# A macaron layer (FFN, S4 convolution, FFN): GpSimd makes the S4 sums and the row split, z in other slots, another order at the end

**Profile.** How to read it: one execution, slowest core, us unless ns; L and a number is a source line. 1 busy time by engine, 2 the same in 40 slices (tenths; PEclk the granted TensorE clock), 3 DMA queues, 4 the chain that set the end, 5 groups by cost and what they waited for, 6 DMA issues and landing times.

```text
span 567.0 us, 12679 instructions
## 1 busy us (share of the span) xinstructions
PE 554.5 (98%) x4814; PEld 449.9 (79%) x4814; DVE 426.4 (75%) x830; ACT 312.9 (55%) x773; POOL 257.3 (45%) x272
## 2 busy tenths in 40 slices
PE   8999999999899899999999999999999999999997
PEld 8644778887688777888778887788877888788975
DVE  5789979997899957888569885798835987455544
ACT  5678425863278631687316873178731676246621
POOL 4379713663037740368403783037830475215510
PEclk9999999999999999999999999999999999999999
DMA  8995521008000691002900029000482003440002
GB/s 266 340 290 194 98 48 25 2 1 136 16 1 2 40 176 27 4 2 29 181 16 2 1 38 172 16 2 1 48 163 62 29 2 53 89 158 1 2 0 76
DMA packets 91417, 39.78 MB, mean 70 GB/s; under 512 B 79740, under 2 KB 85501, under 8 KB 91357
## 3 DMA queue, kind: packets, MB, share of 16 engines
q1 hardware_dynamic: 90461, 38.71, 31.8%
q10 hardware_dynamic: 896, 0.27, 0.2%
HBM read 15.64 MB, written 4.19 MB: 35 GB/s over the span
## 4 chain that ended last, share of the span: by engine, by line
PE 66%; DVE 1%; issue 0%
PE banks L1598 31%; PE banks L1517 23%; PE banks L1560 5%; PE banks L1742 5%; PE banks L1469 2%; PE banks L1537 1%; PE banks L1528 0%; DVE zs L954 0%; DVE X L1078 0%; DVE banks L1036 0%; DVE X L1084 0%; DVE banks L1043 0%; DVE work L1073 0%; DVE work L1022 0%
## 5 line engine op out<-in xcount | busy, mean ns | idle before, releaser
L1598 PE MATMUL banks<-xT,w 128*128 128x256 f16 (+1 forms) x2156 | 260.7, 273 | 3.2 <-DVE work L1022 3.0
L1598 PEld LDWEIGHTS banks<-xT,w 128*128 128x128 f16 (+1 forms) x2156 | 212.3, 100 | 28.5 <-DVE work L1022 4.8
L1517 PE MATMUL banks<-dw,hT 128*128 128x256 f16 (+3 forms) x1408 | 184.0, 286 | 0.0
L1517 PEld LDWEIGHTS banks<-dw,hT 128*128 128x128 f16 (+1 forms) x1408 | 135.4, 98 | 33.7 <-DVE work L1051 0.3
L1022 DVE SCALAR_TENSOR_TENSOR work<-banks,work 128x512 f32<-128x512 f32 (+1 forms) x88 | 60.6, 689 | 46.5 <-PE banks L1560 26.3
L582 POOL TENSOR_SCALAR hT<-work 128x512 f16<-128x512 f32 x70 | 43.9, 627 | 95.4 <-DVE work L1022 95.3
L585 POOL TENSOR_TENSOR hT<-work,hT 128x512 f16<-128x512 f32 x70 | 82.7, 1182 | 5.9
L592 POOL TENSOR_TENSOR z<-zs,z 128x1024 f16<-128x1024 f32 (+1 forms) x28 | 55.8, 2001 | 14.6 <-ACT z L751 14.4
L1036 DVE SCALAR_TENSOR_TENSOR banks<-banks,scales,work 128x512 f32<-128x512 f32 (+1 forms) x77 | 57.7, 750 | 1.0 <-PE banks L1598 0.7
L1043 DVE SCALAR_TENSOR_TENSOR banks<-banks,scales,work 128x512 f32<-128x512 f32 (+1 forms) x77 | 57.7, 750 | 0.2 <-ACT work L818 0.2
L507 POOL TENSOR_TENSOR rstd<-veps,minus_half 128x1 f32<-128x1 f32 x32 | 20.8, 655 | 77.0 <-DVE veps L923 76.8
(11 more groups left out here) (194 smaller groups left out, 696.4 us busy)
## 6 DMA issues: line engine op xcount, KB each, us to landing
out_x<-X SPq DMA_DIRECT2D x15, 256.0 KB, 2.8
X<-in_x SPq DMA_DIRECT2D x1, 2048.0 KB, 10.6
ring<-in_gate_q_t SPq DMA_DIRECT2D x2, 768.0 KB, 10.1
hT<-in_up_q_t SPq DMA_DIRECT2D x2, 768.0 KB, 11.9
X<-in_b SPq DMA_DIRECT2D x2, 560.0 KB, 11.6
X<-in_x SPq DMA_DIRECT2D x1, 1024.0 KB, 13.5
ring<-in_down_q_t SPq DMA_DIRECT2D x1, 1024.0 KB, 12.7
X<-in_x SPq DMA_DIRECT2D x3, 256.0 KB, 4.9
```

The source lines that it names most:

```text
L1517: last = mm(acc(j)[:, 1 - c, 0:width], hT[0:rows[m], m, a, j * P:(j + 1) * P], dw[0:rows[m], m, src], start=(m == 0 and a == 0), stop=(m = ...
L1598: last = mm(dst[0:r, 0:HH], w[:, blocks + k, cols], xT[:, a, 2 * op + k, :], start=(first and k == 0 and a == 0), stop=(k == 1 and a == 1) ...
```

**Timings so far.**

| | us |
|---|---|
| median of three runs | 568.9 (568.78 to 569.53) |
| the profiled execution's own time | 568.82 |
| its span in the profile | 567.0 |
| TensorE (PE) busy | 554.5 (98%) |
| VectorE (DVE) busy | 426.4 (75%) |
| ScalarE (ACT) busy | 312.9 (55%) |
| GpSimd (POOL) busy | 257.3 (45%) |
| granted TensorE clock | 9 of 9 in all 40 slices |

**Task.**

```python
def _L0_ffn_ref(x, gate_q, ..., down_B):          # H = 512, I = 1376, R = 32
    def _qlinear(x, q, scale, A, Bm):
        w = (q.astype(jnp.float32) - Q_ZERO) * (scale * Q_STEP)[:, None]
        y = jnp.einsum('bsh,oh->bso', x, w)
        return y + LR_SCALE * (x @ A @ Bm)
    g = _qlinear(x, gate_q, gate_scale, gate_A, gate_B)
    u = _qlinear(x, up_q, up_scale, up_A, up_B)
    h = jax.nn.silu(g) * u
    return _qlinear(h, down_q, down_scale, down_A, down_B)
...
def _s4_kernel(Lambda, p, q, B, Ct, step, L):     # 64 states, L = 512
    Omega = jnp.exp(-2j * jnp.pi * (jnp.arange(L) / L))
    g = 2.0 / step * ((1.0 - Omega) / (1.0 + Omega))
    c = 2.0 / (1.0 + Omega)
    denom = g[:, None] - Lambda[None, :]
    cauchy = lambda v: (v[None, :] / denom).sum(-1)
    ...
    at_roots = c * (k00 - k01 * (1.0 / (1.0 + k11)) * k10)
    return jnp.fft.ifft(at_roots, L).real
...
x = L0_attn_u                                      # (2, 1024, 512)
x = x + 0.5 * _L0_ffn_ref(_layernorm(x), ...)
x = x + _L0_attn_ref(_layernorm(x), ...)           # causal convolution with the S4 kernel, + D * u
x = x + 0.5 * _L0_ffn_ref(_layernorm(x), ...)
```

**Change tried.** GpSimd gets `s4_sums`, in three parts after its `h_split` of blocks 0 to 2 in tile 1, and `s4_row_split`, at the end of its tile 1. VectorE's `s4_row_join` and `s4_row_scale` stand together behind `down_add(n, 1)`. The z step's second half is spread: one of its two applications in each of slots 7 and 8, the differences in slot 9, the fourth term and the sums in slot 10; ScalarE copies all four of its parts ahead of the last silu. In the last sub-tile, the low rank addition comes between the two halves in another place, the transpose stands after 4 blocks instead of 5 and the low rank product after 8 instead of 10, and the last half store is cut in two, by SyncE's and ScalarE's queues. At the start, one VectorE operation stands earlier.

```diff
+            def s4_product(o, ar, ai, br, bi):
+                pool.tensor_tensor(sw[:, 0, :], ar, br, ALU.mult)
+                pool.tensor_tensor(sw[:, 1, :], ai, bi, ALU.mult)
+                pool.tensor_tensor(sw[:, 2, :], ar, bi, ALU.mult)
+                link(pool.tensor_tensor(sw[:, 3, :], ai, br, ALU.mult))
+                pool.tensor_tensor(cw[:, o, :], sw[:, 0, :], sw[:, 1, :], ALU.subtract)
+                link(pool.tensor_tensor(cw[:, o + 1, :], sw[:, 2, :], sw[:, 3, :], ALU.add))
+            def s4_sums(part):
+                if part == 0:
...
+                    link(pool.tensor_scalar(opk[:, 1, 2:4], opk[:, 1, 2:4], -1.0, None, ALU.mult))
+                    s4_product(0, cs[:, :, 1], cs[:, :, 5], cs[:, :, 2], cs[:, :, 6])
+                elif part == 1:
+                    s4_product(2, opk[:, 0, :], opk[:, 1, :], cw[:, 0, :], cw[:, 1, :])
+                else:
+                    s4_product(4, opk[:, 0, :], opk[:, 1, :], cs[:, :, 3], cs[:, :, 7])
+                    pool.tensor_scalar(cw[:, 4, :], cw[:, 4, :], 1.0, None, ALU.add).then_inc(s_sums, 1)
+            def s4_row_split():
+                pool.wait_ge(s_rscale, 1)
+                link(pool.tensor_scalar(k_row, k_row, k_row_scale[:, 2:3], None, ALU.mult))
+                pool.tensor_scalar(k_pad[:, 0, P:P + L], k_row, 1.0, 0.0, ALU.mult, ALU.add).then_inc(s_pad, 1)
+                pool.wait_ge(s_pad, 2)
+                pool.tensor_tensor(k_pad[:, 1, P:P + L], k_row, k_pad[:, 0, P:P + L], ALU.subtract).then_inc(s_pad, 1)
...
                 for m in range(M - 1):
                     h_split(n, m)
+                    if n == S4_TILE and m < 3:
+                        s4_sums(m)
...
+                if n == S4_TILE:
+                    s4_row_split()
...
                 if more and n >= FAST:
-                    for i in range(4 if s4 else 2):
+                    for i in range(4):
                         z_high(n + 1, 1, i)
                 (gate_silu if n < FAST else sum_silu)(n, M - 1)
                 h_high(n, M - 1)
-                if more and not s4:
+                if n + 1 == FAST:
                     for i in (2, 3):
                         z_high(n + 1, 1, i)
...
+            act.wait_ge(f.x_out, 2 * SUBS + 1)
+            act.dma_start(out_v[P // 2:P, SUBS - 1:SUBS, 0:HH], X[P // 2:P, SUBS - 1:SUBS, 0:HH]).then_inc(s_out, 16)
...
-                elif m in (2, 8):
-                    z_apply(n, m // 8)
-                elif m in (3, 9):
-                    z_differences(n, m // 9)
+                elif m == 2:
+                    z_apply(n, 0)
+                elif m == 3:
+                    z_differences(n, 0)
+                    z_fourth(n, 0)
                 elif m == 4:
                     z_sums(n, 0)
-                elif m == (M - 1 if n - 1 == S4_TILE else M):
+                elif m in (7, 8):
+                    z_apply(n, 1, m - 5)
+                elif m == 9:
+                    z_differences(n, 1)
+                elif m == 10:
+                    z_fourth(n, 1)
                     z_sums(n, 1)
...
                 scale(1)
+                add(1).then_inc(f.dsum, 1)
                 dve.wait_ge(f.dl_mm, k + 1)
+                dve.wait_ge(f.dsum, k + 1)
                 V.scalar_tensor_tensor(X[:, s, :], aux[:, :], 0.5 * LR_SCALE / B_SCALE, X[:, s, :], ALU.mult, ALU.add)\
-                    .then_inc(f.dsum, 1)
-                dve.wait_ge(f.dsum, k + 1)
-                add(1, n * 2 + 2)
+                    .then_inc(f.x_out, 1)
                 dve.wait_ge(f.d_mm[1], n * 2 + 2)
                 scale(0)
-                add(0, n * 2 + 3)
+                dve.wait_ge(f.x_out, SUBS + s + 1)
+                add(0).then_inc(f.x_out, 1)
...
-                    if m == 7 and n == S4_TILE:
-                        s4_sums(0)
-                    if m == 7 and n == S4_TILE + 1:
-                        s4_row_split()
...
-                if s4:
-                    s4_sums(1)
-                elif stats_of is not None:
+                if stats_of is not None and not s4:
                     conv_stats(stats_of, 0)
...
                 if s4:
-                    s4_sums(2)
                     s4_roots(0)
...
+                down_add(n, 1)
                 if s4:
                     s4_row_join()
-                down_add(n, 1)
+                    s4_row_scale()
...
-                if s4:
-                    s4_row_scale()
                 down_read(n, 2)
                 down_add(n, 2)
...
             x_stats(0)
+            ln_scale(0, 0)
             x_stats(1)
-            ln_scale(0, 0)
+            ln_low(0, 0)
             x_stats(2)
-            ln_low(0, 0)
             ln_scale(0, 1)
...
                 if not more:
-                    down_pass(n, 3, 1, range(0, M // 2))
+                    down_pass(n, 3, 1, range(0, M // 2 - 1))
                     pd_transpose(n, 3)
-                    down_pass(n, 3, 1, range(M // 2, M - 1))
+                    down_pass(n, 3, 1, range(M // 2 - 1, M - 3))
                     down_low(n, 3)
-                    down_pass(n, 3, 1, range(M - 1, M))
+                    down_pass(n, 3, 1, range(M - 3, M))
                     return
```

More of the change, by code:

```diff
@@ L155, in s4_macaron @@
         fold = sb("fold", [P, 6, 2])
+        sw = sb("sw", [P, 4, KH])
         d_first = sb("d_first", [1, 1])
@@ L273, in s4_macaron @@
         s_cread = sem("s4_cauchy_copied")
+        s_sums = sem("s4_sums_ready")
         s_fold = sem("s4_coefficients_folded")
+        s_rscale = sem("s4_kernel_row_scale_ready")
         s_row = sem("s4_kernel_row_mm")
@@ L447, in stores @@
                     for i, cols in enumerate((slice(HH, H), slice(0, HH)) if s == SUBS - 1 else (slice(0, H),)):
+                        at = slice(0, P // 2 if i else P)
                         sp.wait_ge(f.x_out, SUBS + s + 1 + i)
-                        sp.dma_start(out_v[:, s:s + 1, cols], X[:, s:s + 1, cols]).then_inc(s_out, 16)
+                        sp.dma_start(out_v[at, s:s + 1, cols], X[at, s:s + 1, cols]).then_inc(s_out, 16)
             for n in range(N2):
@@ L485, in _ @@
             stores(N2 - 1)
-            sp.wait_ge(s_out, 16 * (SUBS + 1))
+            sp.wait_ge(s_out, 16 * (SUBS + 2))
         @block_.gpsimd
@@ L560, in s4_resolvents @@
                                        apart(dsq[:, 1, :]), ALU.mult).then_inc(s_res, 1)
+            def s4_product(o, ar, ai, br, bi):
[7 more added lines that the diff above has]
+                if part == 0:
+                    pool.wait_ge(s_opk, 144)
+                    pool.wait_ge(s_cread, 1)
+                    link(pool.tensor_scalar(opk[:, 1, 2:4], opk[:, 1, 2:4], -1.0, None, ALU.mult))
[11 more added lines that the diff above has]
+                pool.tensor_tensor(k_pad[:, 1, P:P + L], k_row, k_pad[:, 0, P:P + L], ALU.subtract).then_inc(s_pad, 1)
             def conv_rstds(c):
@@ L944, in x_out, with z_apply @@
                     .then_inc(f.xT0[j], 1)
-            def z_apply(n, j):
+            def z_apply(n, j, *groups):
                 q = 2 * (n - FAST) + j
                 after(dve, f.zq_lo, 2 * q - 1)
-                for i, ops in ((2 * j, slice(B11, B21 + 1)), (2 * j + 1, slice(0, 2))):
+                for i in groups or (2 * j, 2 * j + 1):
+                    ops = (slice(B11, B21 + 1), slice(0, 2))[i % 2]
                     k, s = n * TS + i, (n * TS + sub(n, i)) % SUBS
@@ L963, in z_differences, with z_fourth @@
                     .then_inc(f.z_d, 1)
+            def z_fourth(n, j):
+                q = 2 * (n - FAST) + j
                 dve.wait_ge(f.z_d, q + 1)
@@ L1074, in scale, with add @@
                         .then_inc(f.d_read[1], 1)
-                def add(c, reads):
-                    dve.wait_ge(f.d_read[1], reads)
-                    V.tensor_tensor(X[:, s, at[c]], X[:, s, at[c]], dtmp[:, 1, at[c]], ALU.add).then_inc(f.x_out, 1)
+                def add(c):
+                    dve.wait_ge(f.d_read[1], n * 2 + 3 - c)
+                    return V.tensor_tensor(X[:, s, at[c]], X[:, s, at[c]], dtmp[:, 1, at[c]], ALU.add)
                 dve.wait_ge(f.pd_mm, k + 1)
@@ L1120, in plain_blocks @@
                         z_differences(1, m // 9)
+                        z_fourth(1, m // 9)
                     if m in (5, 10):
@@ L1316, in s4_cauchy_copy @@
                               bank[7][:, 0:8 * KH].rearrange("p (k h c) -> p h k c", k=2, h=2)).then_inc(s_cread, 1)
[L1318 to L1328, removed]
             def s4_roots(part):
                 if part == 0:
+                    dve.wait_ge(s_sums, 1)
                     V.tensor_tensor(cw[:, 6, :], cw[:, 4, :], cw[:, 4, :], ALU.mult)
@@ L1385, in s4_row_scale @@
                 link(V.tensor_scalar(k_row_scale[:, 1:2], k_row_scale[:, 0:1], 1e-30, 2.0 ** -13, ALU.max, ALU.mult))
[L1386 to L1392, removed]
```

(1 more changed line is left out.)

**Estimate beforehand.** TensorE was taken as the bound, busy 554.5 of 567.0 us, so only its idle time could be won. 568.9 - 4.8 (stalls) - 0.7 (end) + 0.3 (collisions) = 563.7 us, range 562.8 to 565.4.

**Outcome.** Run time went down by 1.2%.

The changed kernel takes 562.01 us (median of four runs, 561.85 to 562.32), the kernel before 568.84 us beside it (four runs, 568.61 to 569.53): 6.83 us less, a ratio of 0.9877 with a 95% interval of 0.9862 to 0.9893. The span of the profiled execution went from 567.0 to 560.2 us.

What follows compares the result with a forecast made beforehand.

Steps and rivals of the forecast that it cites:

- GpSimd's room for the work: GpSimd waits idle 1.4 to 1.7 us in most slots, so it can take the sums and the row split.
- all four stalls: TensorE idle at 117.0, 148.0, 185.3 and 189.5 us (1.12, 1.73, 1.66, 0.27), where VectorE carries S4 work; all go, -4.8 us.
- 1.8 us of z work: Slot 10 alone overflows VectorE's some 1.4 us free in a slot; down passes cover it.
- The end: After the last matmul only a scaling and half-column addition remain; VectorE ends near 564.2 instead of 564.87, -0.6 to -0.7 us.
- The split of the last half store over two queues: At the kernel's end, the store over two queues gives perhaps 0.1 us more.
- 0.3 us held back for collisions with GpSimd: On the work moved to GpSimd, 0.3 us of the gain is taken back for collisions.
- The rival: GpSimd falls behind in h_split and z_low, holding VectorE and TensorE about 1 us in six tiles: 570.5 us; slower 0.02.
- the start hardly moves: At the head almost nothing changes, since the fixed count of warming matmuls sets the first transposes.

**Why the prediction was right in its direction and too small.**

The whole change took 562.01 us against 568.84, 6.83 us less; 563.7 us had been forecast, 5.2 us less than 568.9.

**The main cause: VectorE no longer does S4 work between the steps that release TensorE's banks.** With only the three S4 moves (sums and row split to GpSimd, the second `down_add` ahead of the row join) the kernel took 562.48 us against 568.59, 6.11 us less, and its trace shows 5.83 us of it between the start and the down products of tile 3. The forecast named this cause, these places and GpSimd's room for the work, and all four stalls went. It did not name what made VectorE so late in the two slots 7: its S4 operations there stood behind GpSimd's subtractions. One sum of 128x4 took 1.56 us where its neighbour took 0.15 (rows in the last section).

**The step that failed was the size of the stalls.** It took TensorE's idle time as the matmul rows show it, 1.12 + 1.73 + 1.66 + 0.27 = 4.78 us, for the time to be won. By the starts of the same low rank product before and after, those places gave 5.88 us, net of 0.30 that came back behind the row join. A matmul of 256 columns is drawn 0.273 us long, while in an undisturbed batch the next one starts after 0.109 us; so a gap shows 0.16 us less than it costs. And behind each gap in a slot stood a second one of 0.2 us, ahead of the low rank product, for `gate_scaled`: it is 0.33 us from start to start, and next to nothing of it shows behind the drawn 0.273 us. In slot 7 of tile 2 the two cost 1.82 + 0.22 us where one of 1.66 was shown. Over all, 4.78 + 4 x 0.16 + 3 x 0.22 - 0.30 = 5.8 us, which is the 5.88 measured but for 0.1. The Trainium skill bears on the first part: its page Perfetto Trace Analysis (Tensor Engine Instruction) states that the profiler estimates a matmul's end and doesn't observe it. This case's rows fit that, with 0.273 drawn against 0.109 from start to start, but don't test it.

**A stall that the matmul rows did not show at all was left out.** In slot 9 of tiles 2 to 5 VectorE's z differences and fourth term stood behind GpSimd's subtractions and held `gate_scaled`, the scaling that releases the gate banks, back; TensorE lost 0.36 to 0.40 us each time. After the spread over slots 7 to 10 that was gone. In its place 0.21 us was lost in slot 10 of each of the four tiles: the forecast put 1.8 us of z work there, the trace shows 2.67 us, again beside GpSimd's subtractions, and the down passes did not cover all of it. The net was some 0.7 us by the steps of the trace. Not all of that is the spread's: the kernel with the old z step and the rest of the change took 562.26 us, 0.25 us more; behind the start its trace was 0.5 us slower, with the stall there in three of the four tiles. In the fourth it went with the S4 moves alone, where GpSimd came later to its subtraction.

**The end was forecast right on VectorE and wrong in the store.** The last addition ended 0.79 us sooner, against 0.6 to 0.7 forecast. The split of the last half store over two queues, forecast to save 0.1 us, cost 0.5 to 0.6: with one queue the kernel took 561.42 us against 562.01, and the span ended 2.16 us after the last addition and not 2.70. So the end gave 0.24 us in place of 0.7. The Trainium skill (Perfetto Trace Analysis, DMA Optimizations) says that smaller transfers may let the whole finish sooner where the DMA engines are idle; here the 64 KB pieces landed after 2.0 and 2.2 us and the 128 KB piece of one queue after 1.7 us, so the measurement decides against it.

**The 0.3 us held back for collisions with GpSimd answered to nothing.** No wait of that kind was seen on the moved work. But 0.3 us was lost in another way: moving the second `down_add` forward alone, with no work moved to GpSimd, won 1.90 us at its stall, of which 0.30 was lost again by the end of the tile. In the whole change 0.17 us was lost there and 0.13 more at the beginning of tile 2. The row join and scale now stand ahead of VectorE's steps for the next sub-tile; that they are the cause is argued from their place. The 5.88 us above are net of it, so the 0.3 of the forecast stands against nothing in the sum below.

**The rival did not come.** The forecast's way to slower was that GpSimd falls behind in `h_split` and holds TensorE for about 1 us in each of six tiles. Behind the start TensorE waited for GpSimd nowhere, and the two operations of `h_split` took 0.62 and 1.18 us on average, before 0.63 and 1.18. Its 570.5 us don't add up from what is given: six times 1 us on 563.7 are 569.7, and the 0.8 us left for slower VectorE operations has no source.

The forecast that the start hardly moves was right (by the diff two VectorE operations stand earlier there, each by one place): 0.09 us, where in the traces of these kernels the beginning of tile 1 lay from 0.70 us later to 0.35 us earlier than that of the kernel before.

The differences add up: +1.1 us on the S4 stalls, +0.7 on z, +0.1 on the start, +0.3 on the collisions, -0.5 at the end, together 1.7 us, which is 563.7 less 562.01.

**What to carry to other kernels.**

Size a stall of TensorE from start to start, against the pitch of an undisturbed batch, and read the waits of the weight loads beside those of the matmuls; the idle time that the matmul rows show was too little at all four stalls here, and in slot 9 they showed none of a loss of 0.36 to 0.40 us. When a late engine releases banks in a chain, look one release further for the second wait. When an operation of VectorE is long beside its neighbours, look at what GpSimd runs at its start. Split a last store over two queues only after measuring it: here one transfer of 128 KB landed sooner than two of 64 KB.

**What the runs showed that was not expected.**

**VectorE's operations stood behind GpSimd's subtractions.** The fourth term and the two sums of z, 128x256 each, are subtractions with two inputs in SBUF, and so are the second operation of `h_split` and GpSimd's others meant here. In the kernel before, such an operation took 0.41 to 0.43 us in the 20 cases with nothing on GpSimd; in all 19 cases that started while a GpSimd subtraction ran it ended 0.28 us after that, and took from 0.99 to 1.37 us. The S4 work in the two slots 7 before shows the same. An operation of 128x4 took 1.56 us, to 116.14, and GpSimd's z ended at 116.12:

```profile
113.35 0.15 DVE L1308 TENSOR_TENSOR cw<-cs 128x4 f32<-128x4 f32 x1
...
114.48 1.64 POOL L592 TENSOR_TENSOR z<-zs,z 128x768 f16<-128x768 f32 x1
114.58 1.56 DVE L1310 TENSOR_TENSOR cw<-cw 128x4 f32<-128x4 f32 x1
```

By these durations a large part of the two stalls was VectorE waiting for GpSimd, the engine to which the change gives the work. The Trainium skill (SBUF — State Buffer, Who interferes with whom) states that a VectorE instruction with two SBUF inputs contends with a GpSimd instruction that reads SBUF. The rows agree; no run here took GpSimd's work away to show it alone.

**The row split took about as long on GpSimd, but that compares unlike things.** Before, on VectorE in the middle of a slot, with two subtractions of GpSimd's beside it (one, which began at 181.12, ended at 182.32; the other is shown). The third operation, at 182.64, took 2.02 us:

```profile
180.70 0.60 DVE L1389 TENSOR_SCALAR ring<-ring,k_row_scale 1x512 f32<-1x512 f32 x1
...
181.34 1.26 DVE L1390 CAST ring<-ring 1x512 f16<-1x512 f32 x1
182.29 1.82 POOL L592 TENSOR_TENSOR z<-zs,z 128x768 f16<-128x768 f32 x1
```

After, on GpSimd at the end of tile 1:

```profile
148.18 1.57 POOL L590 TENSOR_SCALAR ring<-ring,k_row_scale 1x512 f32<-1x512 f32 x1 [16.91 <-DVE k_row_scale L1418]
...
149.84 0.99 POOL L591 TENSOR_SCALAR ring<-ring 1x512 f16<-1x512 f32 x1
...
150.91 1.15 POOL L593 TENSOR_TENSOR ring<-ring 1x512 f16<-1x512 f32 x1
```

That is 3.88 us on VectorE and 3.71 us on GpSimd, which had been waiting for 16.91 us. But VectorE's second and third operations ended 0.28 and 0.55 us after GpSimd's subtractions. The first, with no subtraction beside it at its start, took 0.60 us on VectorE and 1.57 us on GpSimd.
